# A mixture-of-experts layer after cross attention: the first product of each expert tile split into two halves of 64 stationary columns

**Profiler page.** One profiled execution on the slowest core, in us unless ns is written; L12 is line 12 of the kernel. 1 busy time (PEld: TensorE's weight loads), 2 busy tenths in 40 slices (PEclk: granted clock), 3 DMA queues, 4 the chain that ended last, 5 costly groups with the idle time before them and its releaser, 6 DMA issues.

```text
span 242.1 us, 5698 instructions
## 1 busy us (share of the span) xinstructions
PE 220.7 (91%) x1637; PEld 178.8 (74%) x1637; DVE 165.5 (68%) x574; ACT 133.0 (55%) x335; POOL 115.7 (48%) x188
## 2 busy tenths in 40 slices
PE   5988899999999999999999977999999999999930
PEld 4864566666666657556869857999999999999820
DVE  2686687979987878788766850676657676766154
ACT  2228676767474757756624322666666666666400
POOL 2626415163548584757747730244455544546300
PEclk9999999999999999999999997999999999999995
DMA  5983808172405030121031132222232222211295
GB/s 190 350 275 97 238 1 262 51 238 73 136 22 156 17 99 5 50 73 38 22 122 45 60 113 56 68 69 66 76 86 67 68 70 77 69 45 37 47 326 180
DMA packets 23712, 25.06 MB, mean 104 GB/s; under 512 B 4025, under 2 KB 18186, under 8 KB 23682
## 3 DMA queue, kind: packets, MB, share of 16 engines
q1 hardware_dynamic: 20596, 19.61, 27.4%
q0 software_dynamic: 2272, 4.72, 6.0%
q10 hardware_dynamic: 814, 0.37, 0.5%
HBM read 17.84 MB, written 6.85 MB: 102 GB/s over the span
## 4 chain that ended last, share of the span: by engine, by line
PE 74%; DVE 10%; DMA 6%; ACT 3%; issue 2%; SPq 1%; ACTq 1%; POOL 0%; POOLq 0%; DVEq 0%
PE ps L950 14%; PE ps L962 14%; PE ps L763 10%; PE ps L728 9%; PE ps L746 6%; PE ps L884 4%; DVE mx L1051 3%; PE ps L696 3%; DMA eo<-expert_out_scratch 3%; PE ps L938 2%; DVE mx L1054 2%; ACT probs L561 1%; PE ps L710 1%; DVE pT L1062 1%; DMA rows<-in_L_ffn_sb_dram 1%
## 5 line engine op out<-in xcount | busy, mean ns | idle before, releaser
L536 POOL DMA_INDIRECT expert_out_scratch<-ysw,xg x39 | 37.3, 957 | 47.8 <-DVE ysw L1257 47.5
L465 POOL DMA_INDIRECT sorted_scratch<-yr,sloti x32 | 32.2, 1007 | 23.8 <-DVE sloti L1138 16.4
L1264 DVE TENSOR_SCALAR hT<-ps,bT 128x128 f32<-128x128 f32 x78 | 23.8, 346 | 27.9 <-PE ps L950 27.7
L950 PE MATMUL ps<-tx,w 128*128 128x128 f32 x312 | 41.9, 277 | 0.3 <-DVE xa L1144 0.3
L962 PE MATMUL ps<-W,hT 128*128 x312 | 41.2, 275 | 0.0
L950 PEld LDWEIGHTS ps<-tx,w 128*128 128x128 f32 x312 | 38.6, 194 | 0.4 <-DVE xa L1144 0.4
L962 PEld LDWEIGHTS ps<-W,hT 128*128 128x128 f32 x312 | 38.0, 192 | 0.0
L571 ACT COPY pT<-ps 128x512 f32<-128x512 f32 (+2 forms) x48 | 23.4, 545 | 14.3 <-PE ps L746 14.1
L667 ACT ACTIVATE hT<-ps,bT 128x128 f32<-128x128 f32 x78 | 24.5, 363 | 11.8 <-PE ps L950 11.7
L746 PE MATMUL ps<-ident,probs 128*128 128x128 f32 x208 | 30.3, 279 | 0.3 <-ACT pT L571 0.3
L728 PE MATMUL ps<-cT,q 64*128 64x512 f32 (+2 forms) x128 | 26.9, 526 | 2.2 <-ACT probs L561 2.2
(11 more groups left out here) (183 smaller groups left out, 365.6 us busy)
## 6 DMA issues: line engine op xcount, KB each, us to landing
W<-in_L_ffn_ew_dram SPq DMA_DIRECT2D x16, 256.0 KB, 4.7
craw<-in_ctx_dram SPq DMA_DIRECT2D x8, 384.0 KB
cpv<-in_ctx_dram SPq DMA_DIRECT2D x8, 384.0 KB
xg<-sorted_scratch SPq DMA_DIRECT2D x39, 66.0 KB, 1.9
eo<-expert_out_scratch SPq DMA_DIRECT2D x8, 256.0 KB, 5.0
out_dram<-xa SPq DMA_DIRECT2D x4, 256.0 KB, 2.9
xa<-in_x_dram SPq DMA_DIRECT2D x1, 768.0 KB, 5.7
expert_out_scratch<-ysw,xg POOLq DMA_INDIRECT x39
```

The costliest lines, as they stand in the source:

```text
L465: gp.indirect_dma_start(xs_d, bass.IndirectOffsetOnAxis(sloti[b % 2][:, s, k:k + 1], 0), yr[b % YB][:, s, k, :], None).then_inc(sorted_in[ ...
L536: gp.indirect_dma_start(eo_d, bass.IndirectOffsetOnAxis(xg[t % XG][:, DST:DST + 1].bitcast(U32), 0), ysw[t % YW][:], None).then_inc(scatte ...
L950: last = mm(ps[:, 1 + 2 * (t % 2) + j // 2, (j % 2) * P:(j % 2 + 1) * P], w1[t % 3][:, j * P:(j + 1) * P], tx[t % 2][:], start=True, stop= ...
L1264: last = v.tensor_scalar(hT[t % 2][:, j, :], ps[:, 2 + 2 * (t % 2), (j - 2) * P:(j - 1) * P], bT[:, j, bass.ds(e[-1], 1)], 0.0, ALU.add, A ...
```

**Old kernel.**

- measured time: 242.76 us (242.53 to 243.75)
- profiled execution: 243.8 us, span 242.1 us
- PE: 220.7 us busy, 91% of the span
- PEld: 178.8 us, 74%
- DVE: 165.5 us, 68%
- ACT: 133.0 us, 55%
- POOL: 115.7 us, 48%
- L950, up products, PE: x312, 41.9 us busy, 277 ns of one; 14% of the chain that ended last
- L962, down products, PE: x312, 41.2 us busy, 275 ns of one; 14% of the chain
- L763, attention times values, PE: x208, 27.7 us busy, 387 ns of one; 10% of the chain

**Computes.**

```python
# L0_xattn: B, LQ, LK = 8, 256, 1601; QD = 128, KD = VD = 64
q = query @ Wq + bq;  k = ctx @ Wk + bk;  v = ctx @ Wv + bv
x = x + softmax(q @ k.T) @ v            # query = layernorm(x)

# L0_ffn: D, H, O, E, TOPK = 128, 512, 128, 8, 2; T = 2048 tokens
normed = hidden * rsqrt(mean(hidden**2) + 1e-8) * norm_weight    # hidden = layernorm(x)
shared = relu(normed @ sw1 + sb1) @ sw2 + sb2
scores, idx = top_k(sigmoid(flat @ router_w.T), 2)
w = scores / (sum(scores) + 1e-6)
h = relu(einsum('td,edh->teh', flat, ew1) + eb1)
eo = einsum('teh,eho->teo', h, ew2) + eb2
x = x + shared + sum of the two chosen experts' eo, weighted by w
```

**Patch.** Each up product of a tile is issued as two products. The first takes the lower 64 of the 128 stationary columns and writes PSUM partitions 0 to 63, the second takes the upper 64 and writes partitions 64 to 127 of the same columns of the bank. The moving operand, the values, the waits and the semaphores are the same.

```diff
+    MH = P // 2
...
-                        last = mm(ps[:, 1 + 2 * (t % 2) + j // 2, (j % 2) * P:(j % 2 + 1) * P],
-                                  w1[t % 3][:, j * P:(j + 1) * P], tx[t % 2][:], start=True, stop=True)
+                        for m in range(0, P, MH):
+                            last = mm(ps[m:m + MH, 1 + 2 * (t % 2) + j // 2, (j % 2) * P:(j % 2 + 1) * P],
+                                      w1[t % 3][:, j * P + m:j * P + m + MH], tx[t % 2][:], start=True, stop=True)
                         if j % 2 == 1:
                             last.then_inc(tup_full, 1)
```

**After the run.** New time over old: 1.059, so slower.

The changed kernel takes 256.99 us, the median of 4 runs (255.74 to 259.64), beside 242.90 us for the kernel before on the same chip. The ratio, taken from the fast runs alone, is 1.059, with a 95% interval of 1.050 to 1.068: 14.1 us slower. The profiled execution took 257.81 us, with a span of 256.1 us against 242.1 us.

What follows compares the result with a forecast made beforehand. The prediction took TensorE to bound the slot tiles: 156 pairs of half products at 0.05 us more each, with nothing removed in return, add 8 us to 242.9 us. It forecast 250.3 us, with a range of 243.6 to 258 us.

Steps and rivals of the forecast that it cites:

- TensorE bounds the slot tiles, and all it loses there is paid: In the slot tiles, up to down products wait for no other engine; a pair's extra cost is paid 156 times.
- The halves overlap, taken from the attention products of 64 columns: In L763, twelve records take 0.121 us each against 0.215 us in L710, so halves overlap, but not fully for free.
- the upper end of the forecast, 277 us for halves that do not overlap: In the slot tiles, overlap that fails for short products gives up to 277 us.
- An overhead of 0.05 us for each pair, 156 times, 8 us in all: Up products: a pair costs 0.27 us, 0.05 us above a full product's 0.22 us; 156 pairs add 8 us.
- The way to a time that is not slower, a pair that fits into the 0.22 us of a whole product: Up products: the overhead is weight loading hidden here; four 0.055 us loads fill 0.22 us, and the time stays 242.9 us.
- Nothing can be gained, since two records on one half cannot take less than 0.214 us: Up products: two records in a row on one half take 2 x 0.107 us, so a pair cannot go below 0.214 us.

**Why the prediction was right in its direction and short in its size.**

The kernel became 14.1 us slower, 242.9 to 257.0 us. The main cause is that TensorE, which sets the pace of the 39 slot tiles, pays when it goes from products of 128 stationary columns to products of 64 and back. The change made two such changes in every tile: from the transpose to the halved up products, and from these to the whole down products. Elsewhere each weight load runs under the product ahead of it. At a change the first load starts only 0.20 us after the start of the last record ahead of it, 0.07 us before that record's end (the profile models the ends of matmuls), and the weight loads show a gap of 0.17 us. A tile went from 1.90 to 2.22 us, which is 12.06 of the 14.0 us between the spans.

Runs that vary the two separately show it: with the four changes of width that come when only the first and the third up product are halved, a tile took 2.57 us and the kernel 270.87 us, although it has half the pairs; with the first two halved, so two changes and again half the pairs, the kernel took 256.91 us on another chip, where the kernel before took 243.23 us. And with transpose, up and down products all halved, nine pairs in a tile where the change has four, no gap was left, a tile took 1.96 us and the kernel 248.98 us. The Trainium skill, page "TensorEngine Tiling (Array Packing)", section "Key Properties", states it as a rule: "Changing tiling mode (not just tile) drains the TensorE". The traces here agree, with a gap of 0.17 us in the weight loads at each of the changed kernel's changes and none between the halves.

Point by point:

- **TensorE bounds the slot tiles, and all it loses there is paid: right.** 37 tiles at 0.326 us each are 12.06 of the 14.0 us, and the chain after the change still consists of TensorE's blocks there.
- **The halves overlap, taken from the attention products of 64 columns: right, and more than I said.** A pair of records on the two halves takes no longer than one record of a whole product: 16 records took 0.87 us where no change of width stands ahead, against 0.89 us for 8 whole ones. So the upper end of the forecast, 277 us for halves that do not overlap, was never near.
- **An overhead of 0.05 us for each pair, 156 times, 8 us in all: this step failed.** I had divided the 1.45 us of twelve attention records by their number and laid the excess on every pair. Six pairs at the 0.215 us of a whole record are 1.29 us; the other 0.16 us is paid once for the block, on the way in. The way out fell outside the block, on the transposes behind it: 0.70 us for five records, where eight of them take 0.87 us just before, 0.11 each. The measured cost of a pair is 0.87/4 = 0.218 us, not 0.27, so this term should have been zero.
- **The cost of entering and leaving the halves: missing from the sum.** It is 0.15 us into the up products and 0.20 us at the down products, which were not touched; less the 0.02 us that the halves give back, 0.33 us a tile. It was to be seen before. In the attention of the old trace the first weight load of the transposes behind the 64-column products waited 0.39 us, as the timeline shows first; the line behind it is of the chain.

```profile
84.23 1.06 PEld L763 LDWEIGHTS ps<-pT,cpv 128*64 128x64 f32 x12 [0.33 <-ACT pT L571]
85.67 0.53 PEld L746 LDWEIGHTS ps<-ident,probs 128*128 128x128 f32 x5 [0.39 <-issue]
```

```profile
85.74 0.70 PE ps L746 x5
```

- **The way to a time that is not slower, a pair that fits into the 0.22 us of a whole product: this is what a pair does, but not what the kernel does**, because of the changes of width.
- **Nothing can be gained, since two records on one half cannot take less than 0.214 us: right.** A pair took 0.218 us, and the whole gain of the halves is 0.02 us in four products.
- The forecast of 250.3 us was 6.7 us short. Its own sum, 8 us more than 242.8 us, gives 250.8 us; no reason is given for the 0.5 us between. The measured time lay inside the range of 243.6 to 258 us, but by luck: its width had been meant for the overlap and not for this cost.

Two other explanations fell. That the down products became longer (0.89 to 1.09 us) because their register addresses are no longer prepared in time: with a fixed address they still took 1.09 us and the kernel 255.79 us. That each pair costs 0.09 us: with the down products in halves too, the kernel took 252.62 us, not 271.

The first tiles, up to the end of the first down products, went from 7.02 to 8.79 us, and most of that is the clock. These windows of 3 us give the busy time of PE, PEld, DVE, ACT and POOL, then the granted clock: first the kernel before, then the changed one, then the one with the fixed address.

```profile
150.00:153.00 3.00, 2.75 (x24) 2.55 (x24) 1.63 (x4) 2.01 (x7) 0.00 (x0) 0.99 0.32 69
```

```profile
150.00:153.00 3.00, 3.00 (x21) 2.49 (x19) 0.83 (x3) 0.94 (x4) 0.00 (x0) 0.56 0.30 70
```

```profile
150.00:153.00 3.00, 2.91 (x26) 2.33 (x27) 1.73 (x4) 1.15 (x5) 0.00 (x0) 0.84 0.30 69
```

In the window ahead, from 147 to 150 us, the three have 0.50 (1.2 GHz), 0.50 and 0.59, behind a wait in which TensorE was busy for 0.12, 0.43 and 0.50 of 3 us. Then the first is back at 0.99 (2.4 GHz), the second stays low. The third has the same stream of products as the second, and with its earlier return of the clock its first tiles took 7.54 us. So 1.25 of the 1.77 us belong to this one profile, and about 0.5 us are left for the changes of width in the first tiles. The low clock does not go with the changes of width either: the kernel with four of them in a tile had 1.00 in both windows, and the one with none had 0.50 from 150 to 156 us.

**What to carry to other kernels.**

Group products by the width of their stationary operand: what splitting costs is counted by the changes between widths in the stream of TensorE, here about 0.16 us each, and not by the number of split products. Before a product is split, look at what stands ahead of it and behind it, also the single transpose, since a product that nobody touched can be the one that pays. When a price is taken from a block of overlapping records, divide only what repeats in it, and ask of the rest whether it is paid once on the way in or out.

**What the runs showed of the hardware.**

- Two float32 products of 64 stationary and 128 moving columns, on the lower and the upper PSUM partitions, run fully side by side: 16 records in 0.87 us, 0.109 us a pair of records. The Trainium skill, page "TensorE: Matmul & The Clock Gate", section "Part 3: Packing small matmuls — row/col tiling", describes products smaller than the array as running concurrently in it, and the trace agrees.
- A single whole transpose between blocks of halves costs 0.26 us instead of 0.11 us, and the block behind it 1.02 instead of 0.87 us: 0.30 us for one instruction of another width.
- A change into whole products costs more than one into halves or into the single transpose, 0.20 against 0.15 us, and the traces show the difference in the first record behind the change. Where whole down products begin, it takes 0.38 instead of 0.28 us, and their weight loads last 0.19 us. Where the halves begin, it takes 0.32 instead of 0.27 us, and for the transpose 0.33 instead of 0.27 us, and the loads of both last 0.13 to 0.14 us. That the longer load, which nothing hides here, is the reason fits these cases and was not tested by itself.
- In every run the products of 64 columns also wrote one half of the PSUM partitions each. Whether the width or the half makes the change costly is not separated.
